# A table of pair counts and a dense product in place of the third layer's scatter

## The chip, the cores and the metric

The kernel runs on one core of one Trainium2 chip. Its engines are TensorE (PE; PEld is its weight load), VectorE (DVE), ScalarE (ACT), GpSimd (POOL) and SyncE (SP). The metric is device time in microseconds from one call, the median of three runs.

## The reference

Four graph layers follow one another on N = 6250 nodes of 128 features and E = 106,250 edges (a source and a target each, sorted by target, about 17 per node). Each ends in x = layernorm(x + layer(x)). Cut to what matters:

```python
# layer 0: maxima over the edges, two dense 512-wide parts
ew  = 1.0 / (pos[src] - pos[dst])
agg = segment_max(x[src] * ew[:, None], dst)
# layer 1
out = (x @ W1.T + b1 - x @ W2.T) * deg + segment_sum((x @ W2.T)[src], dst)
# layer 2: the one that is changed
out = segment_sum(x[dst], src, num_segments=N)     # out[s] = sum of x[d] over the edges s -> d
# layer 3: attention over edges, weighted sums, a norm over the nodes
```

Layer 2 sums rows by source, while the edges are sorted by target. Written with a table M[d, s] that holds how many edges have target d and source s, it is out = M transposed times x.

## The kernel before

Nodes are cut into 49 tiles of 128 (`NT`; 50 with padding, `NTP`), edges into 832 tiles of 128 (`ET`). A step takes one edge tile into one node tile; there are 880 steps, in 55 turns of 16 (`TURNS`, `U`), four of them to a group (`GS`). Each stage is a block with one program per engine, ordered by semaphores, and a barrier closes it. So stages don't overlap.

- `prepare` (L100) loads the edges, finds the steps, and writes rows of them to DRAM. It transposes 21 tiles of 128 x 128 to get the columns `src_f`, `drel` and `endf`.
- `max_pass` (L310) makes the first layer's maxima. GpSimd gathers one edge tile's rows per step (L370), SP loads resets for half a turn each (L382), VectorE does most of the work.
- `all_have_equal` (L927) counts the nodes for which a short form of the first layer doesn't hold (`lack`). `build` (L2005) branches on it: with these inputs the branch is `layer0` with the tag b, both parts in one.
- `layer0` (L631) goes through two node tiles per iteration, 25 iterations. The chain of an iteration runs between TensorE, VectorE and ScalarE: h0 (L852, `affine` of index 0), its norm (L846 to L857), h1 (L852, index 1), its norm, the class layer and y (L880), its norm (L846, L886), y_nodes (L891). SP stores x2 (L718) at the end of each. GpSimd has nothing to do here.
- `sum_pass` and `finish1` make layer 1: gathers on GpSimd (L993), sums with a 0/1 matrix on TensorE, then the norm.
- `scatter_pass` (L1076) is the third layer. GpSimd clears eight tables of sums (L1118, L1150). Per step TensorE picks the target rows (L1200) and sums the edges of one source within the tile (L1188), VectorE makes the 0/1 matrices (L1222, L1237) and the row numbers (L1247), and GpSimd adds 128 rows to a table in DRAM (L1138), an indirect DMA that accumulates. The eight tables take turns, since two of them in flight must not meet on a row. `finish2` (L1251) loads the eight tables (L1264), adds them to x (L1272) and does the norm (from L607).
- `layer3` is the fourth layer; its longest stages are the score pass (L1499, L1501 on TensorE) and the weighted pass. Its norm over nodes uses f32 matmuls with ones (L1961).

The code is written out by hand, and its order is each engine's program order. `turns` runs the body once with constants and then as a loop.

## Time and profile before

| | us |
|---|---|
| median of 3 runs | 7908.89 (7908.36 to 7910.85) |
| profiled execution | 7909.96, span 7908.2 |
| maxima of the first layer, 140 to 1424 | 1284 |
| first layer's dense part, 1448 to 2488 | 1040 |
| layer 1, 2489 to 3661 | 1172 |
| third layer's scatter, 3661 to 5490 | 1829 |
| its eight sums and norm, 5490 to 5627 | 137 |
| fourth layer, 5627 to 7908 | 2281 |

The stages follow one another, so a stage's length counts in full, and the share of an engine over the whole span (POOL 55%, DVE 55%, PE 54%) says little. What bounds a stage is read from that stage's row in the table of busy time: the engine that is busy for nearly all of it, or, where none is, the chain of waits between them. The granted clock is TensorE's, 0.50 for 1.2 GHz and 1.00 for 2.4.

### The profile page before, as it was taken

What the parts mean: (1) busy time and instruction counts of PE and PEld (TensorE: products, weight loads), DVE (VectorE), ACT (ScalarE), POOL (GpSimd) and SP (SyncE); (2) the same over time, 40 slices, a digit from 0 to 9 for tenths busy, and PEclk for the clock granted to TensorE, in tenths of its full rate; (3) what the DMA queues carried; (4) which work ended last, traced back from release to release, by engine and by line L of the source; (5) the groups of instructions that cost most, each with busy time, mean ns of one, the idle gap of its engine ahead of it and who ended that gap; (6) DMA issues with size and microseconds to landing.
All of it is one profiled execution on the core that took longest, in us unless ns stands there. A gap on an engine that the chain in (4) does not pass through costs nothing. (4 is left out here: it accounts for less than half of the span.)

```text
span 7908.2 us, 101843 instructions
## 1 busy us (share of the span) xinstructions
PE 4306.7 (54%) x17325; PEld 3247.3 (41%) x17326; DVE 4377.0 (55%) x13603; ACT 1381.1 (17%) x3608; POOL 4318.0 (55%) x3787
## 2 busy tenths in 40 slices
PE   1666666566664444440444444442389898745551
PEld 1555555333333333330444444442255555534441
DVE  6999999555554333333333333333745454478856
ACT  0444444111110000000111111110122222210020
POOL 2777777000002777771788888886077777623320
PEclk9555565677776555555656656565555555579985
DMA  5444444100000222224555555556466666635541
GB/s 131 138 137 137 139 138 136 39 3 3 3 3 21 52 53 52 52 53 138 117 98 103 103 101 100 103 102 120 116 175 176 173 177 176 152 95 142 142 110 34
DMA packets 859739, 799.93 MB, mean 101 GB/s; under 512 B 225795, under 2 KB 724662, under 8 KB 859450
## 3 DMA queue, kind: packets, MB, share of 16 engines
q0 software_dynamic: 226352, 291.92, 19.9%
q1 hardware_dynamic: 481746, 465.16, 19.4%
q10 hardware_dynamic: 151592, 42.33, 2.5%
q8 instruction: 14, 0.23, 0.0%
q14 instruction: 35, 0.29, 0.0%
HBM read 638.17 MB, written 165.75 MB: 102 GB/s over the span
## 5 line engine op out<-in xcount | busy, mean ns | idle before, releaser
L1138 POOL DMA_INDIRECT sums<-rows,idx x880 | 1441.9, 1639 | 375.7 <-issue 217.0
L1429 POOL DMA_INDIRECT ring<-xl_rows,idx x896 | 898.1, 1002 | 508.0 <-issue 241.1
L370 POOL DMA_INDIRECT ringa<-x_sign_pos,idxa x880 | 889.7, 1011 | 404.7 <-issue 299.9
L1200 PE MATMUL vps<-x_nodes,hotT 128*128 x1760 | 450.3, 437 | 1043.1 <-DVE hotT L1222 1043.1
L993 POOL DMA_INDIRECT ring<-x,idx x880 | 830.9, 944 | 274.1 <-issue 238.6
L1200 PEld LDWEIGHTS vps<-x_nodes,hotT 128*128 128x128 f32 x1760 | 387.2, 324 | 1101.5 <-issue 1101.5
L1009 PE MATMUL sel<-ring,hot 128*128 128x129 f32 x1760 | 458.6, 441 | 657.4 <-DMA ring<-x,idx 515.2
L1237 DVE TENSOR_TENSOR same<-srcb,src_f 128x512 f32<-128x512 f32 x220 | 152.8, 695 | 1015.6 <-DMA sums<-rows,idx 1015.6
L1501 PE MATMUL zps<-We,eaT 64*128 64x128 f32 x1792 | 710.8, 498 | 0.0
L1009 PEld LDWEIGHTS sel<-ring,hot 128*128 128x128 f32 x1760 | 394.1, 329 | 722.3 <-issue 707.0
L1033 DVE TENSOR_TENSOR acc<-acc,sel 128x129 f32 x880 | 255.4, 290 | 682.0 <-PE sel L1009 587.1
L980 POOL MEMSET ring<- 128x2064 f32 x1 | 1.8, 1817 | 1090.7 <-ACTq L976 1090.7
L426 PE MATMUL sela<-hota,endsa 128*128 128x128 f32 x1760 | 391.1, 392 | 336.1 <-ACT endsa L391 329.7
L1499 PE MATMUL zps<-xr,hotT 128*128 x2688 | 454.2, 301 | 150.9 <-ACT hotT L1481 88.2
L1501 PEld LDWEIGHTS zps<-We,eaT 64*128 64x128 f32 x1792 | 447.3, 309 | 163.7 <-issue 146.2
L1855 PE MATMUL ops<-val,hot 128*128 128x200 f32 x1792 | 364.6, 347 | 266.4 <-DVE out L1874 252.5
L1822 POOL TENSOR_TENSOR val<-rows,val 128x512 f32<-128x512 f32 x224 | 234.6, 1047 | 498.0 <-ACT val L1841 386.2
L426 PEld LDWEIGHTS sela<-hota,endsa 128*128 128x128 f32 x1760 | 334.8, 284 | 416.3 <-DVE acc L486 326.0
L1531 DVE TENSOR_TENSOR z<-zps,ring 128x512 f32<-128x512 f32 x224 | 154.9, 692 | 610.5 <-PE zps L1501 508.4
L1855 PEld LDWEIGHTS ops<-val,hot 128*128 128x128 f32 x1792 | 296.0, 190 | 334.8 <-DVE out L1874 314.6
L1188 PE MATMUL sps<-val,same 128*128 128x128 f32 x1760 | 407.8, 411 | 2.8 <-issue 2.8
L1188 PEld LDWEIGHTS sps<-val,same 128*128 128x128 f32 x1760 | 392.9, 327 | 3.1 <-issue 3.1
(292 smaller groups left out, 8194.8 us busy)
## 6 DMA issues: line engine op xcount, KB each, us to landing
dstb<-dst_in_tile SPq DMA_DIRECT2D x222, 512.0 KB
xl_of_steps<-ring SPq DMA_DIRECT2D x224, 256.0 KB
rows<-xl_of_steps SPq DMA_DIRECT2D x224, 256.0 KB
reseta<-resets SPq DMA_DIRECT2D x110, 512.0 KB
srcb<-src_rows SPq DMA_DIRECT2D x110, 512.0 KB
eaT<-in_eaT SPq DMA_DIRECT2D x896, 32.0 KB
val<-in_ea ACTq DMA_DIRECT2D x896, 32.0 KB
sums<-zero SPq DMA_DIRECT2D x8, 3264.0 KB
```

The costliest lines, as they stand in the source:

```text
L370: p.indirect_dma_start(out=ring[:, k, :], out_offset=None, in_=table, in_offset=bass.IndirectOffsetOnAxis(ap=idx[:, k:k + 1], axis=0)).the ...
L426: ins = t.matmul(sel[q % 2][:, k * P:(k + 1) * P], ends[:, q % 2, k, :], hot[:, q, k, :], start=True, stop=True)
L993: p.indirect_dma_start(out=ring[:, k, 0:F], out_offset=None, in_=table, in_offset=bass.IndirectOffsetOnAxis(ap=idx[:, k:k + 1], axis=0)).t ...
L1009: ins = t.matmul(sel[q % 2][k // 2][:, (k % 2) * FN:(k % 2 + 1) * FN], hot[:, q, k, :], ring[:, q * GS + k, :], start=True, stop=True)
L1033: v.tensor_tensor(to, to, sel[q % 2][k // 2][:, (k % 2) * FN:(k % 2 + 1) * FN], ALU.add).then_inc(s_acc, 1)
L1138: p.indirect_dma_start(out=g.sums[k % CHAINS][:, :], out_offset=bass.IndirectOffsetOnAxis(ap=idx[:, k:k + 1], axis=0), in_=rows[:, k, :], ...
L1188: ins = t.matmul(sps[q % 2][:, k * F:(k + 1) * F], same[:, q % 2, k, :], val[:, q % 2, k * F:(k + 1) * F], start=True, stop=True)
L1200: ins = t.matmul(vps[q % 2][:, k * F:(k + 1) * F], hotT[:, q % 2, k * P:(k + 1) * P], g.xflat[:, bass.ds(T[k] * F, F)], start=True, stop=True)
L1429: p.indirect_dma_start(out=ring[:, c, k, :], out_offset=None, in_=g.xl_rows[0:N, :], in_offset=bass.IndirectOffsetOnAxis(ap=idx[:, q * GS ...
L1499: t.matmul(zk, hotT[:, b, k * P:(k + 1) * P], g.xr3[:, bass.ds(T[k] * (3 * F) + i * F, F)], start=i == 0, stop=False)
L1501: ins = t.matmul(zk, eaT[:, c, k, :], g.We[:, :], start=False, stop=True)
L1855: ins = t.matmul(ops[q % 2][k // 2][:, (k % 2) * FX:(k % 2 + 1) * FX], hot[:, c, k, :], val[:, c, k, :], start=True, stop=True)
```

## The change

Where the short form of the first layer is taken, the third layer is a dense product with a table M of 7040 rows by 8192 columns in DRAM (bf16, a row every 16 KB; rows are targets, columns sources).

- `dense_tables`, a new stage after `prepare`, makes a key per edge from source and target, as rows in DRAM (`keyrow`) and as columns in SBUF (`keycol`), the place of each edge's pair in M, a spare place for each, and `bad`: whether one tile of 128 edges has a single target, or spans 170 targets or more. `bad` is added to `lack`, so such inputs go the old way.
- `max_pass` has its zero tile set by GpSimd, and SP writes 128 rows of 6272 zeros to M in each of the 55 turns.
- `layer0` gets the counting. Per iteration two groups of 17 edge tiles: for each tile VectorE compares its 128 keys with those of the tile before, itself and the tile after (384 columns) and sums: the pair's count, plus 512 for each equal edge that comes before it. After 17 tiles four short operations make the counts bf16 and send every edge with an earlier equal one to its spare place. GpSimd then writes 17 x 128 counts to M, with an indirect DMA per tile, two bytes a place. SP loads the key rows of each group to all partitions.
- `dense_pass` splits x into three bf16 pieces whose sum is x exactly, side by side: 384 columns. SP loads M in chunks of 512 columns, TensorE multiplies tile by tile (49 matmuls to a tile of sources), and VectorE adds the three parts to x.
- `finish2` keeps the norm only; the old scatter and the adding of its tables stay in the other branch.

```diff
--- before.py
+++ after.py
...
-def max_pass(nc, g, tag, table, acc):
+def max_pass(nc, g, tag, table, acc, clear=False):
...
+        if clear:
+            zero = m.sb(f"zero{tag}", [P, NT * P], BF16)
...
+                if clear:
+                    p.memset(zero[:, :], 0.0).then_inc(s_zero, 1)
...
+                    if clear:
+                        s.dma_start(g.M[bass.ds(it * P, P), 0:NT * P], zero[:, :]).then_inc(s_clear, 16)
+                if clear:
+                    s.wait_ge(s_zero, 1)
                 turns(s, body, TURNS)
+                if clear:
+                    s.wait_ge(s_clear, 16 * TURNS)
...
+            keyb = g.posb[:, 0:2 * (HT + 2) * P].rearrange("p (i w) -> p i w", i=2)
+            equal = g.posb[:, 2 * (HT + 2) * P:2 * (HT + 2) * P + 12 * P].rearrange("p (i w) -> p i w", i=4)
...
+            if both:
+                @block.gpsimd
+                def _(p):
+                    def body(it):
+                        for i in range(2):
+                            p.wait_ge(s_cv, (it * 2 + i + 1) * 4)
+                            p.sem_inc(s_go, 1)
+                            for k in range(HT):
+                                p.indirect_dma_start(out=g.M.rearrange("d s -> (d s)").unsqueeze(1),
+                                                     out_offset=bass.IndirectOffsetOnAxis(ap=place[:, i, k:k + 1], axis=0),
+                                                     in_=cnt[:, i, k:k + 1], in_offset=None).then_inc(s_put[i], 16)
+                    turns(p, body, HALF_TILES)
...
+                    if both:
+                        for i in range(2):
+                            if not isinstance(it, int):
+                                s.wait_ge(s_cnt, (it * 2 + i - 1) * HT)
+                            s.dma_start(keyb[:, i, :], g.keyrow.rearrange("k e -> (k e)")[
+                                bass.ds((it * 2 + i) * (HT * P), (HT + 2) * P)].partition_broadcast(P)).then_inc(s_kb[i], 16)
...
+                if both:
+                    for i in range(2):
+                        s.wait_ge(s_put[i], 16 * HT * HALF_TILES)
...
+                    def count(n):
+
+                        if not both:
+                            return
+                        for c in range(counted[0], counted[0] + n):
+                            i, k = divmod(c, HT)
+                            tile = (it * 2 + i) * HT + k
+                            if k == 0:
+                                v.wait_ge(s_kb[i], 16 * (it + 1))
+                            if k >= 4 or not (isinstance(it, int) and i == 0):
+                                v.wait_ge(s_cnt, tile - 3)
+                            v.scalar_tensor_tensor(out=equal[:, k % 4, :], in0=keyb[:, i, k * P:(k + 3) * P],
+                                                   scalar=g.keycol[:, bass.ds(tile, 1)], in1=g.earlier[:, :],
+                                                   op0=ALU.is_equal, op1=ALU.mult, accum_out=cntf[:, k:k + 1]
+                                                   ).then_inc(s_cnt, 1)
+                            if k == HT - 1:
+                                v.wait_ge(s_cnt, tile + 1)
+                                if not isinstance(it, int):
+
+                                    v.wait_ge(s_put[i], it * (16 * HT))
+                                at = bass.ds((it * 2 + i) * HT, HT)
+                                v.tensor_copy(cnt[:, i, :], cntf[:, :]).then_inc(s_cv, 1)
+                                v.tensor_scalar(move[:, :], cntf[:, :], EARLIER, -1.0, ALU.is_ge, ALU.mult).then_inc(s_cv, 1)
+                                v.wait_ge(s_cv, (it * 2 + i) * 4 + 2)
+                                v.tensor_tensor(move[:, :], move[:, :], g.other[:, at], ALU.bitwise_and).then_inc(s_cv, 1)
+                                v.wait_ge(s_cv, (it * 2 + i) * 4 + 3)
+                                v.tensor_tensor(place[:, i, :], g.place[:, at], move[:, :], ALU.bitwise_xor).then_inc(s_cv, 1)
...
+                        count(7 if i else 4)
...
+                        count(4)
...
+                        count(6)
...
+                        count(4)
...
+                        count(5)
...
+                v.tensor_tensor(tot[:, :], tot[:, :], g.bad[:, :], ALU.add).then_inc(s_v, 1)
...
+def dense_tables(nc, g, a):
...
+                ch.link(v.scalar_tensor_tensor(out=high[:, :, :], in0=high[:, :, :], scalar=-512.0, in1=dst_f[:, :, :],
+                                               op0=ALU.mult, op1=ALU.add))
+                ch.link(v.scalar_tensor_tensor(out=key[:, :, :], in0=high[:, :, :], scalar=8192.0, in1=src_f[:, :, :],
+                                               op0=ALU.mult, op1=ALU.add))
...
+                ch.link(v.tensor_scalar(wide[:, :], wide[:, :], 170.0, None, ALU.is_ge))
+                ch.link(v.tensor_tensor(wide[:, :], wide[:, :], whole[:, :], ALU.add))
+                ch.link(v.tensor_reduce(bad[:, :], wide[:, :], AX.X, ALU.add))
...
+                for b in range(KB):
+                    for to in (g.keycol[:, b * P:(b + 1) * P], cols_i[:, 0, b * P:(b + 1) * P], cols_i[:, 1, b * P:(b + 1) * P]):
+                        v.wait_ge(s_tr, i + 1)
+                        v.tensor_copy(to, tr[i % 2][:, 0:P]).then_inc(s_cp, 1)
+                        i += 1
+                v.wait_ge(s_cp, i)
+                ch.link(v.tensor_scalar(mask[:, :], cols_i[:, 1, :], NT * P, -1, ALU.is_ge, ALU.mult))
+                ch.link(v.tensor_scalar(cols_i[:, 1, :], cols_i[:, 1, :], 13, None, ALU.arith_shift_left))
+                ch.link(v.tensor_tensor(g.place[:, :], cols_i[:, 0, :], cols_i[:, 1, :], ALU.bitwise_or))
+                ch.link(v.tensor_scalar(spare_row[:, :], spare_row[:, :], 13, None, ALU.arith_shift_left))
+                ch.link(v.tensor_tensor(spare[:, :], spare[:, :], spare_row[:, :], ALU.bitwise_or))
+                ch.link(v.tensor_tensor(g.other[:, :], g.place[:, :], spare[:, :], ALU.bitwise_xor))
+
+                ch.link(v.tensor_tensor(mask[:, :], mask[:, :], g.other[:, :], ALU.bitwise_and))
+                ch.link(v.tensor_tensor(g.place[:, :], g.place[:, :], mask[:, :], ALU.bitwise_xor))
+                ch.link(v.tensor_tensor(g.other[:, :], g.place[:, :], spare[:, :], ALU.bitwise_xor))
+                v.wait_ge(s_bad, 1)
+                v.tensor_copy(g.bad[:, :], badp[:, 0:1])
...
+def dense_pass(nc, g):
...
+    WC = 4
+    CH = NT // WC
+    PAIRS = CH // 2
+    assert NT == WC * CH + 1 and CH == 2 * PAIRS
...
+        x3 = m.sb("x3d", [P, NT, 3, F], BF16)
+        part = 7
+        rest = m.sb("restd", [P, 2, part, F])
+        mat = m.sb("matd", [P, 2, NT, WC * P], BF16)
...
+                def load(c, b, w):
+                    s.dma_start(mat[:, b, :, 0:w * P],
+                                g.M[0:NT * P, bass.ds(c * (WC * P), w * P)].rearrange("(t p) s -> p t s", p=P)
+                                ).then_inc(s_ld[b], 16)
+
+                def body(it):
+                    for b in range(2):
+
+                        wait(s, s_pe, (it * 2 + b - 1) * WC)
+                        load(it * 2 + b, b, WC)
+                load(0, 0, WC)
+                load(1, 1, WC)
+                with s.Fori(1, PAIRS) as it:
+                    for b in range(2):
+                        s.wait_ge(s_pe, (it * 2 + b - 1) * WC)
+                        load(it * 2 + b, b, WC)
+                s.wait_ge(s_pe, (CH - 1) * WC)
+                load(CH, 0, 1)
...
+                def tile(S, b, k):
+                    wait(t, s_add, S - 3)
+                    for T in range(NT):
+                        ins = t.matmul(ps[k][:, 0:3 * F], mat[:, b, T, k * P:(k + 1) * P],
+                                       x3[:, T, :, :].rearrange("p i f -> p (i f)"), start=T == 0, stop=T == NT - 1)
+                    ins.then_inc(s_pe, 1)
+
+                def body(it):
+                    for b in range(2):
+                        t.wait_ge(s_ld[b], 16 * (it + 1))
+                        for k in range(WC):
+                            tile((it * 2 + b) * WC + k, b, k)
+                turns(t, body, PAIRS)
+                t.wait_ge(s_ld[0], 16 * (PAIRS + 1))
+                tile(CH * WC, 0, 0)
...
+                    link(v.tensor_copy(x3[:, at, 0, :], g.x[:, at, :]))
+                    v.wait_ge(s_x, n)
+                    link(v.tensor_tensor(r, g.x[:, at, :], x3[:, at, 0, :], ALU.subtract))
+                    v.wait_ge(s_x, n)
+                    link(v.tensor_copy(x3[:, at, 1, :], r))
+                    v.wait_ge(s_x, n)
+                    link(v.tensor_tensor(x3[:, at, 2, :], r, x3[:, at, 1, :], ALU.subtract))
+                v.wait_ge(s_x, n)
+                assert n == 4 * NT // part
+
+                def add(S, k):
+                    to = g.xflat[:, bass.ds(S * F, F)]
+                    v.wait_ge(s_pe, S + 1)
+                    v.tensor_tensor(tmp[:, k, :], to, ps[k][:, 0:F], ALU.add).then_inc(s_x, 1)
+                    v.wait_ge(s_x, S * 2 + 4 * NT // part + 1)
+                    v.tensor_tensor(tmp[:, k, :], tmp[:, k, :], ps[k][:, F:2 * F], ALU.add).then_inc(s_x, 1)
+                    v.wait_ge(s_x, S * 2 + 4 * NT // part + 2)
+                    v.tensor_tensor(to, tmp[:, k, :], ps[k][:, 2 * F:3 * F], ALU.add).then_inc(s_add, 1)
+
+                def body(it):
+                    for i in range(2 * WC):
+                        add(it * (2 * WC) + i, i % WC)
+                turns(v, body, PAIRS)
+                add(CH * WC, 0)
...
+    g.M = dram("edge_counts", (TURNS * P, PITCH), BF16)
+    g.keyrow = dram("edge_keys", (KB * P + 2, P))
...
+                    dense_tables(nc, g, a)
+                    max_pass(nc, g, "a", g.xp[0:N, :], g.accT, True)
+                    all_have_equal(nc, g)
...
+                        scatter_pass(nc, g)
+                        add_sums(nc, g)
+                    with nc.Else():
+                        nc.all_engine_barrier()
+                        layer0(nc, g, a, "b", True, True)
+                        sum_pass(nc, g, "1", g.x2[0:N, :], g.acc[:, :])
+                        finish1(nc, g, "")
+        dense_pass(nc, g)
+        finish2(nc, g)
```

Where instructions stand now. VectorE in the first layer's dense part, between the two norms of h1 (`stb` and `mvb` are its statistics), before:

```order
L837 BN_STATS stb<-h1b 128x6
L839 BN_AGGR mvb<-stb 128x2
L840 TENSOR_SCALAR mvb<-mvb 128x1
L845 RECIPROCAL mvb<-rootb 128x1
L846 TENSOR_SCALAR h1b<-h1b,mvb 128x512
L856 TENSOR_TENSOR h1b<-h1b,g2b 128x512
```

and with the change, where `posb` is now the memory of the key rows, `cntfb` the sums, and L904 to L909 the end of the first group of 17:

```order
L914 BN_STATS stb<-h1b 128x6
L916 BN_AGGR mvb<-stb 128x2
L917 TENSOR_SCALAR mvb<-mvb 128x1
L894 SCALAR_TENSOR_TENSOR posb,cntfb<-posb,key_cols,earlier 128x384 x2
L904 CAST cnt_b<-cntfb 128x17
L905 TENSOR_SCALAR move_b<-cntfb 128x17
L907 TENSOR_TENSOR move_b<-move_b,other_places 128x17
L909 TENSOR_TENSOR place_b<-places,move_b 128x17
L894 SCALAR_TENSOR_TENSOR posb,cntfb<-posb,key_cols,earlier 128x384 x2
L922 RECIPROCAL mvb<-rootb 128x1
L923 TENSOR_SCALAR h1b<-h1b,mvb 128x512
L935 TENSOR_TENSOR h1b<-h1b,g2b 128x512
```

Four comparisons and the group's end stand between the statistics and the scaling that follows them. In the whole iteration the comparisons stand in six places: 4, 4, 7, 2 + 2, 6, 4 and 5, the first four ahead of h0.

SP in the same stage, its queue of the first iteration and the loop behind it (ISA rows are waits and register work), before:

```order
L718 DMA x<-x2b 128x128 x2
L61 UNCONDITIONAL_BRANCH
L61 ISA
L718 ISA
L718 DMA x<-x2b 128x128
```

and with the change:

```order
L740 DMA posb<-edge_keys 128x2432 x2
L762 DMA x<-x2b 128x128 x2
L63 UNCONDITIONAL_BRANCH
L63 ISA
L740 ISA
L740 DMA posb<-edge_keys 128x2432
L739 REGISTER_ALU
L740 ISA
L740 DMA posb<-edge_keys 128x2432
L600 ISA
L762 ISA
L762 DMA x<-x2b 128x128
```

The two loads of key rows for an iteration stand behind the x2 stores of the iteration before it, and those wait for its end.

## Rows read from the trace of the kernel before

**Rows 1.** The page's first line: span and number of instructions.
```profile
span 7908.2 us, 101843 instructions
```

**Rows 2.** By stage: length, PE, PEld, DVE, ACT, POOL, clock, DMA, GB/s.
```profile
140.00:1424.00 1284.00, 813.67 (x3520) 676.14 (x3520) 1172.11 (x5173) 533.63 (x1761) 889.69 (x880) 0.61 0.47 135
...
1448.00:2488.00 1040.00, 630.82 (x1600) 336.05 (x1600) 534.10 (x1450) 144.00 (x451) 0.00 (x0) 0.71 0.02 8
...
3661.00:3767.00 106.00, 0.00 (x0) 0.00 (x0) 0.41 (x2) 0.00 (x0) 5.96 (x3) 0.50 0.90 267
3767.00:5490.00 1723.00, 812.35 (x3520) 753.76 (x3520) 638.61 (x3080) 262.68 (x440) 1441.93 (x880) 0.60 0.57 100
5490.00:5585.00 95.00, 0.00 (x0) 0.00 (x0) 48.16 (x8) 0.00 (x0) 0.00 (x0) 0.50 1.00 276
...
5720.00:6920.00 1200.00, 1050.83 (x4480) 671.04 (x4480) 581.71 (x954) 302.77 (x448) 898.09 (x896) 0.50 0.64 171
```

**Rows 3.** In order of time, the scatter's ends: start, length, engine, line, names.
```profile
3662.15 5.54 POOL L1118 MEMSET zero<- 128x6528 f32 x1 [65.62 <-POOLq L76]
...
5491.36 78.36 SPq L1264 DMA_DIRECT2D part<-sums  x8
5505.59 6.82 DVE L1272 TENSOR_TENSOR x_nodes<-x_nodes,part 128x6400 f32<-128x6400 f32 x1 [46.17 <-DMA part<-sums]
...
5591.48 6.82 DVE L607 TENSOR_REDUCE mean<-x_nodes 128x50 f32<-128x6400 f32 x1
```

**Rows 4.** Busy time in a stretch of TensorE's back-to-back f32 matmuls, L1961.
```profile
7798.00:7802.00 4.00, 4.00 (x38) 4.00 (x38) 0.00 (x0) 0.00 (x0) 0.00 (x0) 1.00 0.00 0
```

**Rows 5.** In order of time, TensorE in the score stage.
```profile
6303.09 0.50 PE L1499 MATMUL zps<-xr,hotT 128*128 x3
6303.52 0.79 PE L1501 MATMUL zps<-We,eaT 64*128 64x128 f32 x2
```

**Rows 6.** In order of time, the end of the preparation.
```profile
116.16 1.09 DVE L293 TENSOR_TENSOR drel_r<-rows_f,T 128x896 f32<-128x896 f32 x1
...
121.09 0.48 PE L246 MATMUL tr_ps<-ident,rows_f 128*128 128x128 f32 x1 [33.89 <-DVE T L299]
...
130.51 0.09 DVE L307 MEMSET src_f<- 128x32 f32 x1
```

**Rows 7.** In order of time, VectorE in the scatter stage.
```profile
4503.84 0.34 DVE L1225 SCALAR_TENSOR_TENSOR junk<-srcb,src_f,lower 128x128 f32<-128x128 f32 x1
...
4504.11 0.34 DVE L1225 SCALAR_TENSOR_TENSOR junk<-srcb,src_f,lower 128x128 f32<-128x128 f32 x1
```

**Rows 8.** In order of time, one iteration of the first layer's dense part.
```profile
2000.72 0.69 DVE L852 TENSOR_TENSOR h0b<-bigb,brel1b 128x512 f32<-128x512 f32 x1 [3.58 <-PE bigb L783]
...
2016.15 0.69 DVE L852 TENSOR_TENSOR h1b<-bigb,brel2b 128x512 f32<-128x512 f32 x1 [7.10 <-PE bigb L798]
...
2028.68 0.29 DVE L880 TENSOR_TENSOR yb<-smallb,bclsb 128x128 f32<-128x128 f32 x1 [2.92 <-PE smallb L815]
...
2034.72 0.29 DVE L891 TENSOR_TENSOR y_nodes<-smallb,L1b1b 128x128 f32 x1 [1.53 <-PE smallb L823]
...
2035.82 1.19 SPq L718 DMA_DIRECT2D x<-x2b  x2
...
2037.79 0.29 DVE L866 TENSOR_TENSOR aggb<-finiteb,acc 128x128 f32<-128x128 f32 x1
...
2041.66 0.69 DVE L852 TENSOR_TENSOR h0b<-bigb,brel1b 128x512 f32<-128x512 f32 x1 [3.58 <-PE bigb L783]
```

**Rows 9.** Groups by line, GpSimd's indirect DMAs: busy, mean ns, idle before, releasers.
```profile
L1138 POOL DMA_INDIRECT sums<-rows,idx x880 | 1441.9, 1639 | 375.7 <-issue 217.0 <-DVE idx L1247 114.7 <-DMA sums<-rows,idx 43.3
...
L993 POOL DMA_INDIRECT ring<-x,idx x880 | 830.9, 944 | 274.1 <-issue 238.6 <-PE sel L1009 29.3 <-DVE idx L1018 6.2
```

**Rows 10.** In order of time, ScalarE's queue in the preparation.
```profile
96.13 0.58 ACTq L228 DMA_DIRECT2D edge_tile_of_step<-t_i  x1
108.18 0.25 ACTq L230 DMA_DIRECT2D T<-node_tile_of_step  x1
```

More of the change, by code:

```diff
@@ L44 @@
 PAD = 1 << 20
+PITCH = 1 << 13
+EARLIER = 512.0
 BIG = 3e38
@@ L668, in layer0 @@
         s_chain = m.sem("s_chain" + tag)
+        if both:
+            keyb = g.posb[:, 0:2 * (HT + 2) * P].rearrange("p (i w) -> p i w", i=2)
+            equal = g.posb[:, 2 * (HT + 2) * P:2 * (HT + 2) * P + 12 * P].rearrange("p (i w) -> p i w", i=4)
+            cntf = sb("cntf", [P, HT])
+            move = m.sb("move_b", [P, HT], I32)
+            cnt = m.sb("cnt_b", [P, 2, HT], BF16)
+            place = m.sb("place_b", [P, 2, HT], I32)
+            s_kb = [m.sem(f"s_kb{i}") for i in range(2)]
+            s_put = [m.sem(f"s_put{i}") for i in range(2)]
+            s_cnt, s_cv = m.sem("s_cnt"), m.sem("s_cv")
         s_go = m.sem("s_go" + tag)
@@ L719, in _ @@
                 turns(s, body, HALF_TILES)
+                if both:
+                    for i in range(2):
+                        s.wait_ge(s_put[i], 16 * HT * HALF_TILES)
                 per = 16 * HALF_TILES * (1 if second else 1 + KD)
@@ L893, in body @@
                     ch.end()
+                    assert not both or counted[0] == 2 * HT
                 turns(v, body, HALF_TILES)
@@ L951, in _ @@
                 v.wait_ge(s_v, len(chunks) + 2)
+                v.tensor_tensor(tot[:, :], tot[:, :], g.bad[:, :], ALU.add).then_inc(s_v, 1)
+                v.wait_ge(s_v, len(chunks) + 3)
                 v.tensor_copy(g.lack[:, :], tot[:, :]).then_inc(s_v, 1)
-                v.wait_ge(s_v, len(chunks) + 3)
+                v.wait_ge(s_v, len(chunks) + 4)
             @block.tensor
@@ L1255, in finish2 @@
         part = [m.sb(f"part{i}", [P, NTP, F]) for i in range(2)]
-        mean, var = m.sb("mean2", [P, NTP]), m.sb("var2", [P, NTP])
-        ready, s_root = [], m.sem("s_root2")
-        s, s_ld = m.sem("s_fin2"), [m.sem(f"s_ld2{i}") for i in range(2)]
+        s, s_ld = m.sem("s_fin2g"), [m.sem(f"s_ld2{i}") for i in range(2)]
         with nc.Block() as block:
@@ new lines, in dense_pass, with _, link @@
+def dense_pass(nc, g):
[3 more added lines that the diff above has]
+    assert NT == WC * CH + 1 and CH == 2 * PAIRS
+    with ExitStack() as ctx:
+        m = Memory(nc, ctx)
+        x3 = m.sb("x3d", [P, NT, 3, F], BF16)
+        part = 7
+        rest = m.sb("restd", [P, 2, part, F])
+        mat = m.sb("matd", [P, 2, NT, WC * P], BF16)
+        ps = [m.bank(f"psd{i}") for i in range(4)]
+        s_x, s_ld, s_pe, s_add = m.sem("s_xd"), [m.sem(f"s_ldd{i}") for i in range(2)], m.sem("s_ped"), m.sem("s_addd")
+        tmp = m.sb("tmpd", [P, 4, F])
+        with nc.Block() as block:
+            @block.sync
+            def _(s):
+                def load(c, b, w):
[14 more added lines that the diff above has]
+                load(CH, 0, 1)
+            @block.tensor
+            def _(t):
+                t.wait_ge(s_x, 4 * NT // part)
+                def tile(S, b, k):
[12 more added lines that the diff above has]
+                tile(CH * WC, 0, 0)
+            @block.vector
+            def _(v):
+                n = 0
+                def link(ins):
+                    nonlocal n
+                    ins.then_inc(s_x, 1)
+                    n += 1
+                for c in range(NT // part):
+                    at = slice(c * part, (c + 1) * part)
+                    r = rest[:, c % 2, :, :]
+                    link(v.tensor_copy(x3[:, at, 0, :], g.x[:, at, :]))
[20 more added lines that the diff above has]
+                add(CH * WC, 0)
@@ new lines, in finish2, with _ @@
+def finish2(nc, g):
+    with ExitStack() as ctx:
+        m = Memory(nc, ctx)
+        mean, var = m.sb("mean2", [P, NTP]), m.sb("var2", [P, NTP])
+        tmp = m.sb("tmp2", [P, NTP, F])
+        ready, s_root, s_fin = [], m.sem("s_root2"), m.sem("s_fin2")
+        with nc.Block() as block:
+            @block.vector
+            def _(v):
+                ch = Chain(v, s_fin, 0, 0)
+                ready.append(nodes_layernorm(v, ch, g.x[:, :, :], tmp[:, :, :], mean[:, :], var[:, :], s_root))
+            root_of_variance(block, ready[0], s_fin, var, s_root)
@@ L2002, with build @@
     pass
[L2005 removed]
+def build(nc, a, out):
     g = Shared()
@@ L2064, in build @@
[L2064 to L2074 removed]
+                m0 = Memory(nc, c0)
+                g.keycol, g.place = m0.sb("key_cols", [P, KB * P]), m0.sb("places", [P, KB * P], I32)
@@ new lines, in build @@
+                g.other = m0.sb("other_places", [P, KB * P], I32)
+                g.earlier = m0.sb("earlier", [P, 3 * P])
+                g.bad = m0.sb("bad", [P, 1])
+                with ExitStack() as cp:
+                    g.posb = Memory(nc, cp).sb("posb", [P, NP])
+                    prepare(nc, g, a)
+                    dense_tables(nc, g, a)
+                    max_pass(nc, g, "a", g.xp[0:N, :], g.accT, True)
+                    all_have_equal(nc, g)
+                    lack = nc.values_load(g.lack[0:1, 0:1], min_val=0, max_val=N + 2 * KB * P)
+                    with nc.If(lack > 0):
+                        nc.all_engine_barrier()
+                        layer0(nc, g, a, "f", True, False)
+                        general_tables(nc, g, a)
+                        for q in range(DH // F):
+                            max_pass(nc, g, f"q{q}", g.hq[q][0:N, :], g.accT)
+                            keep_agg2(nc, g, q)
+                        layer0(nc, g, a, "s", False, True)
+                        sum_pass(nc, g, "1g", g.x2[0:N, :], g.acc[:, :])
+                        finish1(nc, g, "g")
+                        scatter_pass(nc, g)
+                        add_sums(nc, g)
+                    with nc.Else():
+                        nc.all_engine_barrier()
+                        layer0(nc, g, a, "b", True, True)
+                        sum_pass(nc, g, "1", g.x2[0:N, :], g.acc[:, :])
+                        finish1(nc, g, "")
```

128 lines of the change are left out of this document (95 added, 33 removed).

## The prediction

> **What bounds the kernel now.** I first took the page's span, 7908.2 us [rows 1], and then the table of busy time by stage, because the layers follow one another with a barrier between them and each has its own limit [rows 2]. The reader is to see there that no engine bounds the whole: the first layer's maximum (140 to 1424) has VectorE busy 1172 of 1284 us; the dense part of the first layer (1448 to 2488) has VectorE busy 534 of 1040 us, GpSimd not at all, and DMA at 0.02; the third layer's scatter (3767 to 5490) has GpSimd busy 1442 of 1723 us while TensorE and VectorE stand under half. Third, the list of instructions in order of time, for where the scatter stage begins and ends and for one iteration of the first layer's dense part. The page's chain of waits reaches back only into the last stage, so it says nothing of those that change.
>
> **What goes.** The stage that is removed runs from the clearing memset on GpSimd at 3662.15 to the start of the layer norm at 5591.48, the eight added partial sums included [rows 3]: 5591.48 - 3662.15 = 1929.3 us. All of it is serial (barriers on both sides), so all of it is gained. The norm itself stays.
>
> **The dense product.** It needs 49 x 49 = 2401 matmuls of 384 bf16 columns. On TensorE an f32 matmul of 128 columns leaves two records, and 38 records came in 4.00 us at clock 1.00 [rows 4]: 210 ns for 128 columns, which at 2.4 GHz is 505 cycles, 4 per column. bf16 ran only at clock 0.50 here: three matmuls of 128 columns from 6303.09 to 6303.52 [rows 5], 143 ns each, 172 cycles at 1.2 GHz. If a bf16 column takes one cycle, that is 128 plus 44 cycles beside it. So a matmul of 384 columns takes 384 cycles if the weight load hides behind the longer stream, 428 if it doesn't: 160 to 178 ns at 2.4 GHz. I take 163 ns, as back-to-back f32 matmuls with a load each show nothing beside their columns: 391 us (384 to 428). The table comes in as 78.7 MB (twelve chunks of 6.42 MB, one of 1.6). The reload of the partial sums moved 276 GB/s in 512-byte pieces [rows 2]; at that rate the chunks take 285 us, behind the product. Ahead of it stands the splitting of x into three pieces: 28 VectorE operations of 896 columns, bounded by the 1.09 us of such an operation [rows 6] with its wait, 1.13: 32 us, longer than the first chunk (23 us and some 3 of latency). With 6 us for the first matmuls at the low clock, the last three additions and the barriers: 32 + 391 + 6 = 429 us.
>
> The weak point is the table's row pitch of 16 KB: each chunk takes 1 KB from each of 6272 rows, always at one offset. No row shows such a load. The nearest are 276 GB/s (512-byte pieces that follow each other) and, as the worst sustained rates, 171 and 100 GB/s in the score and scatter stages [rows 2], which other engines set. The Trainium skill's page DMA: Bandwidth & Descriptors, section Latency and other measured facts, says that row pitches at large powers of two slow copies: 207 GB/s at a pitch of 512 KiB, 103 at 4 MiB. By the first figure the loads would take an estimated 380 us and stay hidden, by the second 764 us and bound the stage; no run here shows either.
>
> The clock is the other. In the score stage TensorE was busy 1051 of 1200 us and yet had 0.50 throughout [rows 2]; in a run of f32 matmuls with no wait between them it reached 1.00 [rows 4]. The dense product is like the second: full tiles, no wait inside a chunk. The Trainium skill's page TensorE: Matmul & The Clock Gate, section What's actually happening, says that the low clock is the default and activity releases it; the trace's back-to-back stream agrees, the score stage shows that a high busy share is not enough. By the first the product is 391 us, by the second twice that.
>
> **New tables.** Three linked groups on VectorE and one on TensorE, after the preparation: 16 operations (nine of 896 columns, at most 1.13 each, seven short ones of about 0.2): 11.6 us; 21 transposes with their copies, as the 21 of the preparation, 121.09 to 130.51 [rows 6]: 9.4 us; nine integer operations of 896 columns: 10.2 us; nine loads ahead of them, some in 4-byte pieces, 12 us; barriers 5. Sum 48 us, between 35 and 80.
>
> **Clearing the table.** 55 writes of 1.6 MB each go behind the reset loads on SP's queue in the maximum stage, 88 MB. At the 267 GB/s of the zero writes [rows 2] that is 331 us of full DMA in 1284 us that use 0.47: the share becomes 0.73. VectorE stays the bound. What queues behind each write is the next reset load, issued half a turn (11.7 us) later and needed another half later; a write takes 6 us. I take 5 us; nothing excludes some tens, if gathers land late.
>
> **Counting, inside the first layer's dense part.** One iteration lasts 2041.66 - 2000.72 = 40.94 us [rows 8], 25 of them. VectorE gets 34 more operations of 384 columns in each. With 128 columns and an accumulator they start 0.27 us apart [rows 7]; between 128 columns at 0.27 and 896 at 1.09 a column costs 1.07 ns, so 384 cost 0.54 us. Twice per iteration four short linked operations follow, at most 0.29 each (aggb's 128 columns, rows 8): 1.2 us. Where they stand against VectorE's waits [rows 8]:
> - four ahead of the first norm, where it waits 3.58 us for TensorE. They need the key rows, though, and SP issues that load only behind the x2 stores at 2035.82 + 1.19. The partial sums took 14.2 us from issue to the first addition for 3.28 MB [rows 3], 2.3 beyond their rate; 1.25 MB thus land within 6.8 us, sooner with its longer pieces. I take 5: landing at 2042.2, counts until 2044.4: 2.7 us late.
> - four before the first norm's scaling: 2.15, on the path.
> - seven against the 7.10 us wait for h2: 3.8, hidden.
> - four and the first group's end: 3.35, on the path.
> - six against 2.92: 0.3.
> - four before y's scaling: 2.15.
> - five and the second group's end against 1.53: 2.4.
> Sum 13.05 us: an iteration of 54.0 us, 326 over 25. GpSimd gets 34 scatters of 128 two-byte values per iteration, never shown here. Nearest from below are the gathers, (830.9 + 274.1) / 880 = 1.26 us each; from above the accumulating scatters, 1441.9 busy and 217.0 of issue over 880, 1.89 us [rows 9]. I take 1.26, as without accumulation it is the gather turned round: 42.8 us of GpSimd per iteration, under the 54. Only the tail shows: the last 17 begin when counting ends, 21.4 us, less 5 for the rest of the iteration and its stores, and 3 to land: 19 us. So 345 us; VectorE's waits for landed scatters come a whole iteration later and cost nothing. Tiny writes are no limit for the DMA queues: 1792 of 4 bytes had landed 12 us after issue [rows 10].
>
> **Sum.** Against the profiled execution, 7909.96 us: 7909.96 - 1929.3 + 429 + 48 + 5 + 345 = 6807.7; that execution lies 1.1 us over the median of 7908.89. Predicted 6806 us, with its own range 6710 to 6900 (counting 250 to 420, the rest as bounded).
>
> **Rivals.**
> - GpSimd becomes the bound of the first layer: a scatter costs 1.89 us as the accumulating one does. 34 take 64 us, more than 54; 850 take 1607, with 33 for the first group and the last landing 1640 instead of 1385: 7061 us. For it: same direction, computed by the same software. Against: a gather of 128 rows has as many addresses.
> - TensorE stays at 1.2 GHz: 2401 x 326 ns = 783 us, 392 more: 7198 us. For it the score stage, against it the unbroken stream of [rows 4].
> - The pitch slows the loads: at 171 GB/s they take 460 us, at 100 GB/s 787; the product then waits for each chunk, 69 to 396 us more: 6875 to 7202 us. That is where the Trainium skill's page DMA: Bandwidth & Descriptors would lead.
> - Slower than before: the scatters of single values cost far more than anything in rows 9. All else gains 1929 - 429 - 48 - 5 = 1447 us, so layer one may grow from 1040 to 2487 us: from 2.9 us per scatter on, the kernel is slower; at 3.2 it would be 8180 us. Only the 1.89 points that way.
> - The change takes the general path instead (a tile of 128 edges with a single target, or one spanning 170): four more maximum stages of 1284 us. Edges are sorted, about 17 per node, so neither occurs.
>
> **How the numbers follow.** Forecast 0.57, GpSimd bound 0.20, low clock 0.07, slow loads 0.11, slower 0.03, general path and the rest 0.02. The range 6680 to 7110 holds the first two and the milder third of the slow loads, about 0.8. Within 0.2% (what a measurement here can tell from no change) means 7893 to 7925 us; only the last mechanism could land there by chance: 0.01. Faster 0.96, slower 0.03.
>
> **What would show it.** The first layer's dense part at 54 us per iteration with GpSimd idle between groups (right) or without a gap (first rival); the duration of the new scatters near 0.95 busy or 1.54; VectorE's wait for the key load at the head of an iteration, 4 us; the product's stage with granted clock 1.00 and no wait for chunks; the maximum stage still at 1284 us. I would be wrong altogether if the scatters took over 2.9 us.

## The result, and the profile after

The changed kernel takes 6893.92 us (median of 8 runs, 6888.88 to 6898.97) against 7909.65 us before (8 runs): ratio 0.8716, 95% interval 0.8706 to 0.8725. That is 88 us above the point predicted: inside the wide range (6680 to 7110), and inside the prediction's own (6710 to 6900) by only 6 us. The page's first line of the changed kernel, answering to [rows 1]:

```profile
span 6894.6 us, 93255 instructions
```

Busy time by stage, columns as in [rows 2]: the maximum stage, the first layer's dense part, and the stage of the dense product, which stands where the scatter stood.

```profile
186.00:1532.00 1346.00, 826.23 (x3520) 686.23 (x3520) 1161.96 (x5169) 533.54 (x1761) 890.55 (x880) 0.58 0.60 194
1561.00:2985.00 1424.00, 631.74 (x1600) 349.40 (x1600) 1028.34 (x3350) 143.99 (x451) 912.81 (x851) 0.65 0.16 50
...
4156.00:4581.00 425.00, 391.66 (x2401) 235.30 (x2401) 72.49 (x176) 0.00 (x0) 0.00 (x0) 0.96 0.61 185
```

Between instructions that stand in both traces the time went as follows ("first iteration" is the first operation on the maxima, lowb's; "ring" is the memset that opens the summing stage):

| Stretch | before, us | after, us | change | forecast |
|---|---|---|---|---|
| start to the first index cast of the maximum stage (tables) | 147.2 | 184.9 | +37.7 | +48 |
| index cast to `high` (maximum stage, with the clearing) | 1276.9 | 1347.3 | **+70.4** | +5 |
| `high` to the first iteration | 42.0 | 47.5 | +5.4 | 0 |
| 25 iterations of the dense part | 1020.3 | 1359.4 | +339.1 | +326 |
| last y_nodes to ring (tail) | 3.2 | 45.9 | **+42.7** | +19 |
| ring to the start of the scatter or of the product | 1172.5 | 1171.6 | -0.9 | 0 |
| scatter and sums, or product, to the norm | 1929.3 | 424.1 | -1505.2 | -1500.3 |
| norm to the end | 2316.7 | 2313.9 | -2.8 | 0 |

The misses add to 89 us: the maximum stage 65, the tail 24, the iterations 13, the rest -13.

**The product.** Group by line, then its first instruction and the norm behind it, in order of time (answering to [rows 3]):

```profile
L1528 PE MATMUL psd<-x3d,matd 128*128 128x384 bf16 x2401 | 391.7, 327 | 90.6 <-DVE x3d L1559 90.6
```

```profile
4187.30 4.91 PE L1528 MATMUL psd<-x3d,matd 128*128 128x384 bf16 x21 [90.56 <-DVE x3d L1559]
...
4580.68 6.82 DVE L621 TENSOR_REDUCE mean<-x_nodes 128x50 f32<-128x6400 f32 x1 [0.75 <-PEq L78]
```

The matmuls run 391.7 / 2401 = 163 ns apart (the 327 are records that overlap). TensorE's only wait is for x's split; its 90.6 us reach back into the norm of the stage before, the split itself takes 31. No wait names matd, the loaded chunks.

**The maximum stage.** The extra 70 us are not on the gathers. VectorE's waits there: line, releaser, us in total, times, longest.

```profile
DVE acc L500 <- issue: 79.4, 177, 0.8
DVE junka L515 <- issue: 75.8, 55, 1.5
```

Before, the same two lines had 68.5 us and 0.2 us. So one operation stalls 55 times, once per turn, for about 1.4 us, and its releaser is "issue": nothing that VectorE waits for by a semaphore. One such turn in order of time, VectorE and then SyncE's queue:

```profile
1022.55 0.29 DVE L500 TENSOR_TENSOR acc<-acc,sela 128x128 f32 x1 [0.33 <-PE sela L440]
1022.75 0.69 DVE L537 TENSOR_TENSOR hota<-iota_n,drel 128x512 f32<-128x512 f32 x1
1024.88 0.35 DVE L515 SCALAR_TENSOR_TENSOR junka<-iota_n,drel,posb 128x128 f32<-128x128 f32 x1 [1.44 <-issue]
```

```profile
1020.73 0.33 SPq L390 DMA_DIRECT2D reseta<-resets  x1
1021.26 0.36 SPq L392 DMA_DIRECT2D edge_counts<-zeroa  x1
```

Here hota is the 0/1 matrix of a group of four edge tiles, and junka is the first of the four operations that pick the value of each edge's target. Between the two the code loads four tile numbers from `T` in SBUF into VectorE's registers (tiles_of, L481); junka needs them to know which columns to read. That line's own entry, durations in ns as least, median, most:

```profile
L481 DVEq TENSOR_LOAD <-T x440: 337/344/1792, 184.9 to 1529.0; - x147
```

In the same view of before the most is 592 ns, once, for the first load. In this trace 55 of the 440 loads take 1.71 us on average, each about 1.55 us behind the issue of a clearing write; the others take 0.34 us.

**The dense part.** The head of one iteration, in order of time (answering to [rows 8]):

```profile
2229.47 0.98 SPq L762 DMA_DIRECT2D x<-x2b  x2
...
2230.99 0.97 SPq L740 DMA_DIRECT2D posb<-edge_keys  x2
...
2231.37 0.29 DVE L945 TENSOR_TENSOR aggb<-finiteb,acc 128x128 f32<-128x128 f32 x1
...
2238.10 0.62 DVE L894 SCALAR_TENSOR_TENSOR posb<-posb,key_cols,earlier 128x384 f32<-128x384 f32 x1 [6.44 <-DMA posb<-edge_keys]
...
2240.26 0.69 DVE L930 TENSOR_TENSOR h0b<-bigb,brel1b 128x512 f32<-128x512 f32 x1
```

The counts start 0.54 us apart, as forecast, but the keys are used 7.1 us after their issue, not 5. GpSimd's group, and the tail with the places of the last group and its first and last scatter:

```profile
L725 POOL DMA_INDIRECT edge_counts<-cnt_b,place_b x850 | 912.8, 1074 | 545.7 <-DVE place_b L909 294.3 <-issue 251.4
```

```profile
2938.02 0.18 DVE L909 TENSOR_TENSOR place_b<-places,move_b 128x17 int32<-128x17 int32 x1
...
2939.32 0.98 SPq L762 DMA_DIRECT2D x<-x2b  x2
...
2943.68 0.97 POOL L725 DMA_INDIRECT edge_counts<-cnt_b,place_b  x1 [0.31 <-issue]
...
2964.07 0.97 POOL L725 DMA_INDIRECT edge_counts<-cnt_b,place_b  x1 [0.30 <-issue]
2984.95 1.82 POOL L1065 MEMSET ring<- 128x2064 f32 x1 [19.91 <-ACTq L1061]
```

A scatter takes (912.8 + 251.4) / 850 = 1.37 us, and GpSimd waits for places 25 times: it has slack in every iteration. The last group's places are ready at 2938.2, but GpSimd is still at the group before and starts it 5.5 us later. The last scatter starts 24.8 us behind the last stores, and 19.9 us pass between its end and the next stage.

### The profile page after: what moved, and what is told of

Read it like the earlier page. It is cut to its first block and busy times, and to the rows that moved or that the text cites. A ratio compares the mean times of both kernels' runs of the same rounds, so it can differ in the third digit from the quotient of the medians.

```text
span 6894.6 us, 93255 instructions
## 1 busy us (share of the span) xinstructions
PE 3906.9 (57%) x16229; PEld 2757.6 (40%) x16230; DVE 4269.5 (62%) x12637; ACT 1118.0 (16%) x3168; POOL 3790.0 (55%) x3763
## 5 line engine op out<-in xcount | busy, mean ns | idle before, releaser
L725 POOL DMA_INDIRECT edge_counts<-cnt_b,place_b x850 | 912.8, 1074 | 545.7 <-DVE place_b L909 294.3
L894 DVE SCALAR_TENSOR_TENSOR posb<-posb,key_cols,earlier 128x384 f32<-128x384 f32 x850 | 474.3, 615 | 146.4 <-DMA posb<-edge_keys 144.9
L1528 PE MATMUL psd<-x3d,matd 128*128 128x384 bf16 x2401 | 391.7, 327 | 90.6 <-DVE x3d L1559 90.6
L2191 DVE TENSOR_TENSOR out<-out,ops 128x200 f32 x896 | 321.6, 359 | 98.3 <-PE ops L2172 1.2
L1816 PEld LDWEIGHTS zps<-xr,hotT 128*128 128x128 bf16 x2688 | 223.6, 121 | 363.1 <-issue 356.4
L448 PE MATMUL msgTa<-ident,msga 128*128 128x128 f32 x880 | 244.8, 433 | 198.0 <-DVE msga L508 193.6
L416 ACT ACTIVATE sga<-ringa,zsa 128x128 f32<-128x128 f32 x880 | 281.4, 390 | 380.8 <-DVE zsa L564 379.6
```

What stands on the lines that cost most here:

```text
L725: p.indirect_dma_start(out=g.M.rearrange("d s -> (d s)").unsqueeze(1), out_offset=bass.IndirectOffsetOnAxis(ap=place[:, i, k:k + 1], axis= ...
L894: v.scalar_tensor_tensor(out=equal[:, k % 4, :], in0=keyb[:, i, k * P:(k + 3) * P], scalar=g.keycol[:, bass.ds(tile, 1)], in1=g.earlier[:, :],
L1528: ins = t.matmul(ps[k][:, 0:3 * F], mat[:, b, T, k * P:(k + 1) * P], x3[:, T, :, :].rearrange("p i f -> p (i f)"), start=T == 0, stop=T == ...
L1816: t.matmul(zk, hotT[:, b, k * P:(k + 1) * P], g.xr3[:, bass.ds(T[k] * (3 * F) + i * F, F)], start=i == 0, stop=False)
L2191: v.tensor_tensor(to, to, ops[q % 2][k // 2][:, (k % 2) * FX:(k % 2 + 1) * FX], ALU.add).then_inc(s_out, 1)
```

## Experiments

Three things were open: whether the clearing alone makes the stall and what in it; whether the key wait is a late issue; and what the tail is made of. The kernel before took 7903, 7910 and 7902 us in the three sessions of these runs, so a gain of a few microseconds over the changed kernel (6893.92 us, measured beside 7909.65) is read from the ratios or from a stage.

**Clearing alone, on the kernel before.** The 55 writes with their memset and semaphores, nothing else:

```diff
+                    if clear:
+                        s.dma_start(g.M[bass.ds(it * P, P), 0:NT * P], zero[:, :]).then_inc(s_clear, 16)
```

> The kernel before with nothing added but the 55 clearing writes of 1568 KB beside its max stage (nothing reads the cleared table). Theory: the clearing writes by themselves cost VectorE a stalled register load of the tile numbers once per turn, 1.70 us in place of 0.34 us, 55 x 1.36 = 75 us, so 7910 + 70 to 75 = 7980 to 7985 us, and the loads of 1.7 us stand in its trace 54 or 55 times. Rival: the 70 us of the max stage come from the rest of the change (the tables ahead of it, the moved code), then the time stays at 7910 to 7916 us and every register load takes 0.34 us.

Measured 7974.02 us beside 7903.35 in the same session, +70.7 us, ratio 1.0089 (1.0072 to 1.0106). The register loads:

```profile
L479 DVEq TENSOR_LOAD <-T x440: 336/344/1834, 143.4 to 1492.9; - x147
```

55 of them are slow, 1.73 us on average. The stage takes 1352.7 us, as against 1276.9, so the clearing makes the whole of its growth; the rival (tables, moved code) falls.

**Rows a quarter as wide, on the kernel before.** `0:NT * P` becomes `0:NT * P // 4` on both sides.

> The kernel before with 55 clearing writes of as many rows, each row a quarter as wide (392 KB in place of 1568 KB; nothing reads the table). If the stall comes with the number of writes or of rows, 7980 to 7985 us again. If it goes by the bytes, a quarter of 75 us: 7925 to 7930 us. If only a write that lasts longer than the gap to the next register load can hit it, 7910 us.

Measured 7937.28 us, +33.9, ratio 1.0043 (1.0026 to 1.0060).

```profile
L479 DVEq TENSOR_LOAD <-T x440: 336/344/1211, 143.1 to 1456.4; - x147
```

Still 55 slow loads, but of 1.06 us: an excess of 0.72 where the full width had 1.39. So the excess goes neither by the count of writes alone nor in proportion to the bytes; none of the three expectations gave its number.

**Each write released 2 to 3 us later.**

```diff
                     if clear:
+                        s.wait_ge(s_hot, it * NG + 3)
                         s.dma_start(g.M[bass.ds(it * P, P), 0:NT * P], zero[:, :]).then_inc(s_clear, 16)
```

> The changed kernel with each clearing write released some 2 to 3 us later, by the one-hot matrix of the turn's third group, so that the register load that was hit has gone ahead of it and the next comes about 4 us behind. Theory, the stall is a collision of one register load with the start of the write: the 1.7 us loads go, max stage 1346 down to 1275 us, 6894 - 70 = 6824 us. Rival, the write costs the stage as much wherever it stands (DMA engines shared with the gathers, or a load is hit later): 6894 us, with the stalls at another load or with waits on gathers.

Measured 6869.12 us, ratio 0.8688 (0.8674 to 0.8703): 25 us less, not 70, and of the 25 the stage itself shows 18 (1329.0 us).

```profile
L482 DVEq TENSOR_LOAD <-T x440: 336/343/1442, 180.5 to 1506.3; - x147
```

The load that had been hit is quick again, and the next one, 3.75 us behind the issue, is slow instead (1.36 us on average, 54 times); junka's stall is gone, and the additions at L501 wait 137.5 us for issue in place of 79.4. So the theory held in that a load is slow beside a write, and fell in taking the hazard for the write's first two microseconds. In the changed kernel a full write takes 8.6 to 9.9 us from issue to landing, and yet the loads 7.0 us or more behind the issue are quick there: not all the time of a write is a hazard.

**Four pieces per turn.** Each clears 32 rows (392 KB) and is released by its own group's one-hot matrix.

```diff
+                def piece(it, q):
+                    s.wait_ge(s_hot, it * NG + q + 1)
+                    s.dma_start(g.M[bass.ds(it * P + q * (P // NG), P // NG), 0:NT * P], zero[0:P // NG, :]
+                                ).then_inc(s_clear, 16)
```

> The changed kernel with each turn's clearing write cut into four of 32 rows (392 KB each), each released by the one-hot matrix of its group, so that the next register loads of tile numbers come some 3.7 us after it. If a register load is slow only while a write is under way, and a piece is through in that time, the 55 slow loads go and with them what the later release left (55 us of excess in the loads): 6869 - 45 to 55, that is 6815 to 6825 us. Rival, each piece slows one load by the 0.72 us that the quarter-wide rows cost: 220 x 0.72 = 158 us more than without writes, 6820 + 158 = 6978 us.

Measured 6869.71 us, ratio 0.8684 (0.8670 to 0.8699). Neither expectation: there are still 54 slow loads, one a turn but for the first, not 0 and not 220.

```profile
L489 DVEq TENSOR_LOAD <-T x440: 338/344/1561, 181.2 to 1505.2; - x147
```

The order of the code explains which one: the second piece stood behind the second reset load on SyncE and so was held until that load's release; it went out 1.46 us ahead of the register load that was slow (and 0.42 us ahead of one that was quick). The three others, in the median 3.7 to 4.9 us ahead of the next loads, hit none. In the next run it goes out ahead of that reset load:

```diff
                         s.dma_start(reset[:, h, :], rows.partition_broadcast(P)).then_inc(s_rst[h], 16)
+                        if clear and h == 0:
+                            piece(it, 0)
+                            piece(it, 1)
+                        if clear and h == 1:
+                            piece(it, 2)
+                            piece(it, 3)
```

> As the run with four pieces a turn, but the second piece now goes out with its own group's one-hot matrix, ahead of the second reset load, where before it stood behind that load and came 1.46 us ahead of a register load (that load took 1.3 us, 55 times; the loads 3.7 to 4.9 us behind the three other pieces took 0.34 us). Theory, a register load is slow when a write has been issued 1 to 2 us ahead of it, and not 3.7 us behind a 392 KB piece: no load over 0.4 us is left, 6870 - 50 = 6820 us, within 5 us of the stage without any write. Rival, one slow load a turn is left wherever the pieces go, since it is the turn's bytes that cost it: 6870 us.

Measured 6818.43 us, ratio 0.8626 (0.8612 to 0.8640).

```profile
L490 DVEq TENSOR_LOAD <-T x440: 337/342/591, 181.1 to 1451.2; - x147
```

No slow load is left, the same bytes are cleared in the same stage, and that stage takes 1273.3 us, against 1276.9 before the change. The write was never too much for the DMA engines or the gathers; its place beside a register load was the price.

Between these two runs the first form of the pieces was also run together with the edits of the two sections below (key loads, later wait):

> The changed kernel with all three: key loads ahead of the x2 stores (measured alone at 6762 us, 132 us less), the later wait for the scatters and the clearing writes in pieces. If the three gains stand in different stages and add, 6762 - 70 - 18 = 6674 us. If the pieces cost 158 us, 6762 + 84 - 18 = 6828 us. If only the later wait fails, 6692 us.

Measured 6748.8 us, ratio 0.8531 (0.8516 to 0.8545), which is none of the three expected figures: 13 us under the early keys alone, and 20 by the stage (1327.5 us after 1347.8), because the slow load a turn was still there.

**Key loads ahead of the stores.**

```diff
-                    if second:
-                        for j in range(2):
-                            act.wait(s, it, "x2", j)
...
+                    elif second and not isinstance(it, int):
+                        put_x2(it - 1)
```

> The changed kernel with the stores of x2 of one iteration of the first layer issued behind the key loads of the next, so that SyncE no longer holds the first key load back until the iteration before has ended. Theory, the wait of 5.8 us at the head of each iteration is the load being issued too late: with the keys there the four first counts end at about 2.2 us behind agg, h0's first product is there at about the same time, so 5.5 us of each iteration go, 25 x 5.5 = 137 us, 6894 - 137 = 6757 us. Rival one: the wait passes to the product of the first layer, half of it is kept, 6894 - 70 = 6824 us. Rival two: the load is slow for its own sake (a row broadcast to 128 partitions) and stays late, 6894 us.

Measured 6761.99 us, ratio 0.8557 (0.8542 to 0.8571), 132 us less; the period, the time of one iteration, falls from 54.38 to 49.43 us, 124 us over 25. In the waits of the changed kernel, then of this one:

```profile
DVE posb L894 <- DMA posb<-edge_keys: 144.9, 25, 6.4
```

```profile
DVE h0b L937 <- PE bigb L837: 30.1, 36, 1.3
```

The wait for keys is gone from the list; 30 us of it passed to the first product. So the price was that of the late issue.

**A later wait for the scatters' landing.** SyncE's wait for s_put moves from the end of the dense part into the summing stage.

> The changed kernel with the wait for the landing of all scatters moved from the end of the first layer to the summing stage behind it. GpSimd still issues its last scatter 25.7 us after the last x2 store; what can go is the 17.7 us between that and SyncE's release, if nothing of the summing stage needs the scatters: 6894 - 18 = 6876 us. Rival one, the summing stage's gathers stand behind the same backlog of scatters on GpSimd's queue and start that much later: 6894 us. Rival two, the whole tail of 43 us goes: 6852 us.

Measured 6888.29 us, ratio 0.8708 (0.8693 to 0.8722), which overlaps the changed kernel's interval: no gain is shown, and 6894 was the first rival's figure. The wait of the next stage's first instruction:

```profile
POOL ring L1060 <- POOLq L78: 16.9, 1, 16.9
```

It names GpSimd's own queue: in this trace GpSimd starts nothing for 16 us after its last scatter, though nothing ahead of the barrier waits for a landing. So SyncE's wait was not what holds the stage. The changed kernel's trace agrees: SyncE was released at 2982.8, and GpSimd's own next instruction started only at 2984.2.

**No scatters.** The loop on GpSimd and the waits for s_put are left out.

> The changed kernel without the 850 scatters of the first layer (counts and places are still computed; the table stays zero, so the third layer's sum over neighbours is left out). If GpSimd's scatters lie wholly beside VectorE in the 25 iterations and cost the tail alone, the tail of 45.6 us shrinks to about 3 us as before the change and the iterations keep their 54.4 us: 6894 - 43 = 6851 us. Rival, the scatters also slow the iterations (their packets beside the key loads, waits for landings): 6820 us or less, with a period under 53.5 us.

Measured 6847.75 us, ratio 0.8666 (0.8652 to 0.8681), 46 us less, 42.5 of them in the tail, with a period of 54.30 us. In order of time, the end of the dense part:

```profile
2933.95 0.98 SPq L749 DMA_DIRECT2D x<-x2b  x2
...
2937.09 1.82 POOL L1046 MEMSET ring<- 128x2064 f32 x1 [1432.18 <-ACTq L1042]
```

The tail is 3.4 us again and the iterations are as long as with scatters: these cost the tail alone.

**All three edits together.** Early keys, the later wait and the second form of the pieces.

> The changed kernel with the key loads ahead of the x2 stores, the later wait for the scatters, and the clearing writes in pieces that go out ahead of the second reset load. If the gains of the three stages add: 6762 - 70 - 6 = 6686 us. If a slow register load a turn is left, 6749 us as in the run with the three before it.

Measured 6692.62 us, ratio 0.8467 (0.8453 to 0.8481): faster than both kernels, 201 us below the changed one. The stages keep what each edit gave alone (maximum stage 1274.6 us, period 49.41, tail 44.9).

## Why the prediction came out as it did

- **What goes** (1929.3 us): right; the stages on both sides of it moved by 0.9 and 2.8 us.
- **The product** (429, of it 391 at 163 ns): 424 us and 163 ns. The taken value, nothing beside the columns, was the right end. The low-clock rival is out: the granted clock of the stage is 0.96. So are the slow loads: a chunk of 6.42 MB must come within the 196 matmuls of the one before, 31.9 us, and TensorE waited for none, so the loads kept at least some 201 GB/s at a pitch of 16 KB. From 4156 to 4187 us, while x was split, they moved 300 GB/s at a DMA share of 0.98. The slowing that the Trainium skill's page DMA: Bandwidth & Descriptors, section Latency and other measured facts, states for pitches of 512 KiB and more was thus no bound here; a load at such a pitch was not run.
- **New tables** (48): 37.7 us, inside its bounds of 35 to 80.
- **Clearing the table** (5): this step failed, at 70.4 us. Two of its sizes were off, but they are not the cause: a write took 9.1 us in the median, not 6, and the DMA share rose to 0.60, not 0.73. It asked what queues behind the write and what the gathers share with it, and called VectorE the bound as if that hid the write. The right question was what VectorE's own queue fetches: a register load of tile numbers, 0.34 us when undisturbed, stands in that queue ahead of arithmetic that cannot start without it. The clearing alone on the kernel before (+70.7 us) and the pieces out of its way (stage at 1273 us) show it. "Some tens" was allowed for, but by a wrong mechanism (late gathers): VectorE's waits for ringa are 7.2 us, against 8.3 before.
- **Counting** (13.05 us per iteration): 13.56, but the closeness is in part luck. The 2.7 us for the late key load were sized with 5 us from issue to landing, where the prediction's own working gave 6.8 and 7.1 were measured (its landing time of 2042.2 should also read 2042.0). Issuing the load early took 4.95 us off each iteration, so the late load cost more than 2.7 and the rest of the counting about 8.6, where the sum has 10.35: two errors that nearly cancel. Seeing that this load stands behind the stores was right; that its price could be had back was not noticed.
- **The tail** (19): 42.7 us, mis-sized in two parts. The last 17 scatters took 21.4 us, as reckoned, but they did not begin when counting ended: the two groups of an iteration are counted only 18.9 us apart, less than 17 scatters take even at the 1.26 us forecast, and the group before took 23.3. So GpSimd came to them 5.5 us late, and the last one ended 25.7 us behind the stores. And 3 us were taken for the last landing, where 19.9 passed. With 4.1 us, not 5, for the rest of the iteration: 5.5 + 21.4 + 19.9 - 4.1 = 42.7.
- **Rivals.** GpSimd as the bound: refuted by its wait in each iteration and by the period without scatters, 54.30 against 54.38. A scatter of 1.37 us is also far from the 2.9 that would have made the kernel slower. A term that no part of the sum had is the 5.4 us between `high` and the first iteration. Of these, 4.3 lie between the last operation of the count of `lack` and the first load of the next stage, 6.0 us before and 10.3 after, where the program branches; why the branch takes longer stays open.

## What to carry to other kernels

A transfer that fits the DMA engines' idle share need not be free when an engine on the critical path loads registers from SBUF in its own queue: list those loads, and issue large writes in pieces at moments when none follows within some microseconds (here 3.3, for pieces of 392 KB). A prefetch that stands behind a store on an in-order queue can cost most of its latency in every iteration (here 4.95 of 7.1 us), so the order of that queue is worth an edit of its own. A stall whose releaser reads "issue" and that comes exactly once per turn points at queue instructions that the busy time leaves out; their durations are in the entry of their own line.

## What the runs showed of the hardware

- VectorE's register load from SBUF took 0.34 us in the median and up to 0.59 us undisturbed. Behind a write of 128 rows of 12,544 bytes it took 1.71 us when it came 1.55 us after the issue and 1.36 us at 3.75 us. It took 0.36 us at 0.53 us after the issue (the load at 1021.79), and 0.34 us from 5.0 us on, although such a write lands only 8.6 us or more behind its issue. With rows of 3136 bytes it took 1.06 us at 1.55 us. Behind 32 rows of 12,544 bytes it took 1.34 us at 1.46 us and 0.35 us at 3.75. By which path the two meet is not settled. The Trainium skill's page DMA: Bandwidth & Descriptors, section Latency and other measured facts, gives a tensor_load a floor of about 600 ns; here the undisturbed ones took little more than half of that in the median, and the measurement decides.
- In each of the first 24 iterations the last semaphore increment of the second group's scatters arrived 1.16 us behind the end of their last instruction, and the group's increments were spread over 18.6 to 19.6 us. In the last iteration the increments kept that pace until about 2940 us, when the other engines had ended their work, and then fell behind: the last group's were spread over 33.5 us, and the last arrived 17.7 us behind the last instruction. In the run with the later wait GpSimd itself started nothing for 16.2 us there, though nothing on it waited for a landing. What delays both is open; no run separated it.
